# A decode layer on one core: attention's chain one step deeper, the projection's first heads split inside attention's last steps, and the last low part of x ahead of the rotary angles

## The edit

- In attention, step g transposes the probabilities of g-3 (was g-2) and multiplies those of g-4 (was g-3) with the values. `values_new`, `spread_new` and `keep_o` come a step later, and so does the release of a value buffer (`v_free`: first scores of step 5, was step 4). The release of the key buffer stays in the last step.
- The high parts of the output projection's first two weight tiles and of the first two heads' outputs are made between ScalarE's last steps of attention, and TensorE no longer waits for the last group's output to be stored before it starts on head 0. Weight block 14 is loaded when the last probabilities are transposed, ahead of the small tables.
- At the start, the low part of x's last quarter is made ahead of the angles (`positions`, `lower_x`, `angles`). TensorE waits for the angles and the sines at the third and fourth tile of block 1, where their PSUM banks are taken, instead of before block 1. ScalarE copies two value tiles and splits half of block 2 before it takes the sines.

The diff:

```diff
--- before.py
+++ after.py
@@ -527,6 +527,9 @@
                         load_kv(bb * 2 + par, par)
 
                 load_w(h, 15)
+                sp.wait_ge(new_turned, QUADS * (h + 1))
+                sp.sem_inc(sp_past, 1)
+                load_w(h, 14)
                 sp.wait_ge(o_done, QUADS * (h + 1))
                 sp.sem_inc(sp_past, 1)
                 with sp.If(h < 1):
@@ -536,7 +539,6 @@
                                      (svec[:, 7, :], bass.AP(rows_d.tensor, 6 * NSTATE, [[0, P], [1, NSTATE]])),
                                      (svec[:, 9, :], bass.AP(rows_d.tensor, 7 * NSTATE, [[0, P], [1, NSTATE]]))]:
                         sp.dma_start(dst, src).then_inc(space_in, 16)
-                load_w(h, 14)
                 with sp.If(h < 1):
                     sp.dma_start(dft.rearrange("p r c n -> p (r c n)"), dft_d).then_inc(dft_in, 16)
                 sp.dma_start(xD, xT_d[:, ds(h * HT, HT)].rearrange("(c p) t -> p c t", p=P))\
@@ -759,13 +761,19 @@
                     act.wait_ge(misc_in, 16 * NMISC)
 
                     nc.scalar.activation(gain[:, 0:1], dls[:, 1:2], ACT.Exp, scale=-1.0).then_inc(gain_ready, 1)
+                for m in range(2, TILES):
+                    store_v(0, m)
+                for c in range(2):
+                    upper(2, c)
+                with act.If(h < 1):
                     act.wait_ge(ang_ready, 1)
                     nc.scalar.activation(trig[:, 0:512], angs, ACT.Sin).then_inc(trig_ready, 1)
                     nc.scalar.activation(trig[:, 512:1024], angc, ACT.Sin).then_inc(trig_ready, 1)
-                for m in range(2, TILES):
-                    store_v(0, m)
+                for c in range(2, KC):
+                    upper(2, c)
                 for n in range(KU):
-                    upper(2 + n // TILES, n % TILES)
+                    if n >= TILES:
+                        upper(3, n % TILES)
                     squares(n)
                     if n < 2:
                         store_v(0, n)
@@ -842,9 +850,9 @@
 
                         nb, u = (b, 1) if g == 0 else ((b + 1) % HB, 0)
                         upper_q(u, nb * (HQ * SEQ) + u * GU * D)
-                    if g % GU == 1 and not (first and g < GU):
+                    if g % GU == 2 and not (first and g < GU):
                         spread_new(b if g > GU else b - 1, int(g < GU))
-                    if g % GU == 0 and not first:
+                    if g % GU == 1 and not first:
                         keep_o(b - 1, g // GU)
                     if g == 3 and not last:
                         mask_of(b + 1, 1 - par)
@@ -879,13 +887,8 @@
                             step(bb * 2 + 1 + n, 1 - n, g, False)
                 for g in range(HK):
                     step(HB - 1, 1, g, False, True)
-                spread_new(HB - 1, 1)
-                keep_o(HB - 1, 0)
-                keep_o(HB - 1, 1)
-
-
-                act.wait_ge(ot_read, QUADS * (h + 1))
-                for head in range(HQ):
+
+                def upper_w(head):
                     n, a = head // 4, head % 4
                     if a == 0:
                         act.wait_ge(w_in[n % SLOTS], h * w_count(n) + w_landed(12 + n))
@@ -893,8 +896,26 @@
                         act.wait_ge(parts_used, h * HQ + head - 2)
                     nc.scalar.activation(whi[:, a, :], slot(n % SLOTS)[:, a, :], ACT.Copy)\
                         .then_inc(whi_ready, 1)
-                    nc.scalar.activation(ohi[:, a, :].rearrange("p (b t) -> p b t", b=HB),
+
+                def upper_o(head):
+                    if head == 0:
+                        act.wait_ge(ot_read, QUADS * (h + 1) - 1)
+                    if head == HQ // 2:
+                        act.wait_ge(ot_read, QUADS * (h + 1))
+                    nc.scalar.activation(ohi[:, head % 4, :].rearrange("p (b t) -> p b t", b=HB),
                                          oT[:, :, head, :], ACT.Copy).then_inc(ohi_ready, 1)
+
+                upper_w(0)
+                upper_w(1)
+                keep_o(HB - 1, 0)
+                upper_o(0)
+                spread_new(HB - 1, 1)
+                upper_o(1)
+                keep_o(HB - 1, 1)
+                for head in range(HQ):
+                    if head >= 2:
+                        upper_w(head)
+                        upper_o(head)
                     if head == 7:
                         with act.If(h < 1):
 
@@ -980,6 +1001,10 @@
                     for m in range(TILES):
                         if n == 1:
                             pe.wait_ge(out_ready, KC * (h + 1))
+                            if m == 2:
+                                pe.wait_ge(ang_ready, 1)
+                            elif m == 3:
+                                pe.wait_ge(trig_ready, 2)
                         elif n > 1:
                             pe.wait_ge(swp_ready, h * NQK + i * (4 * TILES) + (n - 2) * TILES + m + 1)
                         tile(n, m, bank(m), i)
@@ -1004,7 +1029,6 @@
                                               start=False, stop=(c == KC - 1))
                         if c == KC - 1:
                             mm.then_inc(proj_ready, 1)
-                pe.wait_ge(trig_ready, 2)
                 whole_block(1)
                 whole_block(2, after=TILES - LAG)
                 with pe.Fori(0, 2) as i:
@@ -1049,7 +1073,7 @@
                     q = slice(a * D, (a + 1) * D)
 
                     mm = nc.tensor.matmul(PS[:, at:at + mid], q_hi[:, u, q], hi[:, 0:mid], start=True, stop=False)
-                    if g == GU and not first:
+                    if g == GU + 1 and not first:
 
                         mm.then_inc(v_free, 1)
                     nc.tensor.matmul(PS[:, at + mid:at + LK], q_hi[:, u, q], hi[:, mid:LK], start=True, stop=False)
@@ -1073,7 +1097,7 @@
                     for c in range(4):
                         mm = nc.tensor.transpose(PS[:, 2048 + c * P:2048 + (c + 1) * P],
                                                  prob(g % PRING)[:, c * P:(c + 1) * P], ident)
-                        if c == 0 and g == HK - 3:
+                        if c == 0 and g == HK - 4:
 
                             mm.then_inc(k_free, 1)
                     mm.then_inc(pt_ready, 1)
@@ -1085,7 +1109,7 @@
                         pe.wait_ge(spread_ready, GU * (h * QUADS + b * UNITS + u))
                     nc.tensor.transpose(PS[:, 2560:2688], prob_new[:, u, :], ident).then_inc(new_turned, 1)
 
-                def values(b, par, g, first):
+                def values(b, par, g):
                     s = h * STEPS + b * HK + g
                     gg = g % HK
                     u, a = gg // GU, gg % GU
@@ -1095,11 +1119,11 @@
 
                         less = 16 if par == 0 else 0
                         pe.wait_ge(v_in[par], h * (n_in * HB // 2 - less) + (b - par) * (n_in // 2) + n_in - less)
-                    if a == 0 and not (first and g < 2 * GU):
-
-                        pe.wait_ge(ot_read, h * QUADS + b * UNITS + u - 1)
+                    hb = b if g >= 0 else b - 1
+                    if a == 0 and isinstance(hb, int) and hb == 0:
+                        pe.wait_ge(v_read, h * (2 * TILES) + TILES + 3 + u)
                     elif a == 0:
-                        pe.wait_ge(v_read, h * (2 * TILES) + TILES + 3 + u)
+                        pe.wait_ge(ot_read, h * QUADS + hb * UNITS + u - 1)
                     pe.wait_ge(pt_main, s + 1)
                     at = 512 * (6 + u) + a * D
                     for c in range(4):
@@ -1107,9 +1131,9 @@
                                               probT[:, g % 2, c * P:(c + 1) * P], start=(c == 0 and a == 0), stop=False)
                     mm.then_inc(pv_done, 1)
 
-                def values_new(b, par, u, first):
-
-                    if first and u == 0:
+                def values_new(b, par, u):
+
+                    if isinstance(b, int) and b == 0 and u == 0:
                         pe.wait_ge(spread_clear, h + 1)
                         pe.wait_ge(first_vnew_in, 16 * (h + 1))
                     pe.wait_ge(spread_ready, GU * (h * QUADS + b * UNITS + u + 1))
@@ -1119,18 +1143,18 @@
                 def attend(b, par, first, start=0):
                     for g in range(start, HK):
                         scores(b, par, g, first)
-                        if not (first and g < 2):
-                            turn_probs(b, g - 2, first)
-                            if g == 5:
+                        if not (first and g < 3):
+                            turn_probs(b, g - 3, first)
+                            if g == 6:
                                 turn_new(b, 0, first)
-                            elif g == 1:
+                            elif g == 2:
                                 turn_new(b - 1, 1, False)
-                        if not (first and g < 3):
-                            values(b, par, g - 3, first)
-                        if g == 7:
```

(44 more changed lines are left out.)

## The computation

```python
def _L0_cond_ref(x, Wq, Wk, Wv, Wo, q_norm_w, k_norm_w, k_cache, v_cache, block_table, cache_seqlens):
    # HQ 32 heads, HK 8 key heads, D 128; a cache of 16 pages of 32 tokens for each sequence
    q = _rope(_rmsnorm(einsum('bsd,ed->bse', x, Wq).reshape(bsz, seqlen, HQ, D), q_norm_w), pos)
    k = _rope(_rmsnorm(einsum('bsd,ed->bse', x, Wk).reshape(bsz, seqlen, HK, D), k_norm_w), pos)
    v = einsum('bsd,ed->bse', x, Wv).reshape(bsz, seqlen, HK, D)
    k_all = concatenate([k_cache[block_table].reshape(bsz, 512, HK, D), k], axis=1)
    v_all = concatenate([v_cache[block_table].reshape(bsz, 512, HK, D), v], axis=1)
    scores = where(valid, einsum('bqhd,bkhd->bhqk', q, repeat(k_all, 4)) * SCALE, -1e30)
    o = einsum('bhqk,bkhd->bqhd', softmax(scores), repeat(v_all, 4))
    return einsum('bse,de->bsd', o.reshape(bsz, seqlen, HQ * D), Wo)
...
    x = x + _L0_attn_ref(_L0_cond_ref(x, ...), ...)        # a causal convolution of length 512
    x = x + _L0_ffn_ref(_L0_cond2_ref(x, ...), ...)        # two dense layers with low-rank parts
```

## The kernel as it stood

| | |
|---|---|
| median of 3 runs | 1270.46 us (1269.95 to 1273.42) |
| profiled execution, its own time | 1272.64 us |
| its span | 1270.7 us |
| TensorE (PE) busy | 1234.1 us, 97% |
| VectorE (DVE) busy | 810.5 us, 64% |
| ScalarE (ACT) busy | 809.2 us, 64% |
| GpSimd (POOL) busy | 753.3 us, 59% |
| granted TensorE clock, mean | 0.999 |
| read from HBM | 203.33 MB |

### Profiler output for the unedited kernel

How to read it: one execution, slowest core, us unless ns; L and a number is a source line. 1 busy time by engine, 2 the same in 40 slices (tenths; PEclk the granted TensorE clock), 3 DMA queues, 4 the chain that set the end, 5 groups by cost and what they waited for, 6 DMA issues and landing times.

```text
span 1270.7 us, 28683 instructions
## 1 busy us (share of the span) xinstructions
PE 1234.1 (97%) x7378; PEld 1033.0 (81%) x7378; DVE 810.5 (64%) x1725; ACT 809.2 (64%) x2258; POOL 753.3 (59%) x884
## 2 busy tenths in 40 slices
PE   6999999999999998999999999999999999999998
PEld 5778888899989986866777888888899998978756
DVE  5876666766766777962339766666676776655422
ACT  5676677778888874432336666778787888653320
POOL 3444467888888884433223433778888888754330
PEclk9999999999999999999999999999999999999999
DMA  6343288999999955406144242899999999434300
GB/s 229 123 134 119 96 229 227 227 232 242 237 234 234 233 139 180 145 1 199 42 161 138 96 153 90 243 217 234 226 241 239 224 234 241 108 115 145 91 32 34
DMA packets 147978, 214.82 MB, mean 169 GB/s; under 512 B 24949, under 2 KB 119479, under 8 KB 142136
## 3 DMA queue, kind: packets, MB, share of 16 engines
q1 hardware_dynamic: 130568, 204.86, 59.8%
q10 hardware_dynamic: 17328, 9.04, 2.4%
HBM read 203.33 MB, written 10.49 MB: 168 GB/s over the span
## 4 chain that ended last, share of the span: by engine, by line
PE 77%; SPq 10%; DVE 4%; issue 4%; ACT 2%; DMA 2%; ACTq 0%; DVEq 0%
PE PS L1106 14%; PE PS L1074 7%; PE PS L969 5%; PE PS L975 5%; PE PS L971 5%; PE PS L1171 4%; PE PS L1162 4%; PE PS L1168 4%; SPq L479 4%; SPq L464 4%; PE PS L1116 4%; PE PS L1213 2%; PE PS L955 2%; PE PS L1039 2%; PE PS L1041 2%
## 5 line engine op out<-in xcount | busy, mean ns | idle before, releaser
L622 POOL TENSOR_TENSOR kv_parts<-kv,k_hi 128x544 fp32r<-128x544 f32 x192 | 258.2, 1345 | 46.7 <-ACT k_hi L798 42.8
L1106 PE MATMUL PS<-probT,kv 128*128 128x128 f32 x2048 | 271.2, 275 | 5.2 <-DMA kv<-in_vpages 3.7
L1106 PEld LDWEIGHTS PS<-probT,kv 128*128 128x128 f32 x2048 | 248.8, 192 | 7.2 <-issue 5.9
L582 POOL TENSOR_TENSOR ring_parts<-ring,kv_parts 128x512 fp32r<-128x512 f32 x96 | 127.1, 1328 | 214.9 <-ACT kv_parts L685 186.8
L1594 DVE COPY probT<-PS 128x512 f32<-128x512 f32 x256 | 175.5, 686 | 3.1 <-PE PS L1074 3.1
L839 ACT ACTIVATE ring<-ring,smin 128x544 f32<-128x544 f32 x192 | 143.7, 748 | 39.4 <-DVE smin L1588 37.8
L1588 DVE CUSTOM_DVE_ANT_0 ring<-PS,mask,rq 128x544 f32<-128x544 f32 x192 | 149.8, 780 | 21.0 <-PE PS L1062 13.7
L798 ACT ACTIVATE k_hi<-kv 128x544 fp32r<-128x544 f32 x192 | 125.9, 657 | 56.8 <-PE PS L1062 50.5
L644 POOL TENSOR_TENSOR ring_parts<-ring,kv_parts 128x512 fp32r<-128x512 f32 x64 | 86.2, 1352 | 99.1 <-ACT kv_parts L894 99.1
L610 POOL TENSOR_SCALAR ring<-ring,rinv 128x512 f32<-128x512 f32 x192 | 133.3, 694 | 0.0
L1627 DVE TENSOR_TENSOR qo_parts<-qo,kv_parts 128x512 fp32r<-128x512 f32 x64 | 86.6, 1362 | 58.0 <-ACT kv_parts L896 55.2
(11 more groups left out here) (219 smaller groups left out, 2782.4 us busy)
## 6 DMA issues: line engine op xcount, KB each, us to landing
kv<-in_kpages SPq DMA_DIRECT2D x512, 128.0 KB, 2.6
kv<-in_vpages SPq DMA_DIRECT2D x512, 128.0 KB
ring<-in_w SPq DMA_DIRECT2D x44, 1024.0 KB, 5.1
v_new<-kv ACTq DMA_DIRECT2D x16, 256.0 KB, 4.3
k_new<-kv ACTq DMA_DIRECT2D x16, 256.0 KB, 2.3
kv<-k_new SPq DMA_DIRECT2D x32, 128.0 KB, 2.4
kv<-v_new SPq DMA_DIRECT2D x32, 128.0 KB
kv<-in_xT SPq DMA_DIRECT2D x8, 256.0 KB, 5.2
```

Source lines behind the costliest of these rows:

```text
L622: nc.gpsimd.tensor_tensor(kbuf_lo(par)[:, :, g, :], kbuf(par)[:, :, g, :], k_hi[:, e % 2, :].rearrange("p (j t) -> p j t", t=PSIZE), ALU.s ...
L1106: mm = nc.tensor.matmul(PS[:, at:at + D], vbuf(bpar)[:, c, gg * D:(gg + 1) * D], probT[:, g % 2, c * P:(c + 1) * P], start=(c == 0 and a = ...
```

## Measured

Run time stayed within half a per cent, down by 0.4%.

The kernel after the change takes 1268.3 us (median of 20 runs, 1265.61 to 1271.15). The kernel before, run beside it, takes 1273.26 us (20 runs, 1269.95 to 1279.29). The ratio is 0.996, with a 95% interval of 0.995 to 0.997: faster by 5 us, where 10.2 us were forecast, and above the range of the prediction (1255.5 to 1266.0 us). The forecast started from the 1270.46 us of the first three runs, so that 2.8 us of its distance to the measured time are that base. The profiled executions have spans of 1270.7 us before and 1265.5 us after.

A forecast was written before the change was run, and what follows sets the result against it. TensorE was taken to bound nearly all of the kernel, busy 1234.1 of 1270.7 us, leaving idle time at three joins to win. Joins 6.0, start 3.7 and value pages 0.5 made 10.2 us: 1260.2 us, range 1255.5 to 1266.0.

The forecast's parts named there:

- What was forecast for the joins: Both ends of attention: TensorE's 5.8 us of waits for first split heads shrink to about 0.3 us; 6.0 us in sum.
- 0.5 us for the deeper order: Attention's end: one more step covers the chain from last scores to last transposed probabilities, perhaps 0.5 us.
- 1.5 us of waits for VectorE's low parts: Ends of attention: most of TensorE's 1.5 us wait for the first split heads' low parts was to go.
- What was forecast for the start: Kernel start: 3.2 us wait for x's last low part plus about 1.9 us of slow groups; 3.7 of 5.1 us stay.
- a cost of 1.4 us in the first half: Start: not all 5.1 us stay, since VectorE's rotation of the first key tiles moves up less than TensorE.
- The slow groups behind the old wait: Start: weight loads slow after the wait, 1.59 us against 0.87 us later; about 1.9 us over two or three groups.
- What was forecast for attention itself: Inside attention: first value pages, needed a step later, may give 0.5 us.
- the strongest way to slower: Attention's streaming: keys 0.5 us late cost 14 us over 28 sequences, less 10 gained: 1274.5 us; chance of slower 0.03.

## Review

### Why the change won 5 us and not 10

**The main cause of the 5 us is that the output projection's first heads are split inside attention's last steps.** Before, TensorE stood 2.1 us at each of the two joins for ScalarE's first high part, 2.7 us lay between the starts of attention's last product and of head 0, and the first three products of head 0 then took 1.7 us from start to start (0.4 us of it a wait for GpSimd), where the next three took 0.7 us. After the change 0.1 us lies between the two starts. With this part alone on the kernel before, the time is 0.9959 of it (0.9943 to 0.9975); with this part alone taken out of the kernel after, the wait of 4.3 us in two pieces is back and the ratio is 0.9992 (0.9982 to 1.0001), where the whole change has 0.996 (0.995 to 0.997). So this part gives the whole of the measured gain, and the new start and the deeper order of attention together add nothing that the timed runs resolve.

The forecast of 10.2 us was 6.0 (joins) + 3.7 (start) + 0.5 (attention). By the traces of the kernel before and the kernel after, 5.2 us came as 4.4 - 1.5 + 2.3.

**What was forecast for the joins: 6.0 us, of them 0.5 us for the deeper order. The gaps went as forecast, and 4.4 us came** (2 x 2.6 us of gaps, 0.8 us in the second half's heads, less 1.6 us in the first half's). The 0.5 us is not seen: with the first heads' parts alone and the old depth, head 0 follows attention's last product just as closely. And the forecast read 1.5 us of waits for VectorE's low parts as waits at the joins. In the trace before, these three waits lie at 491.9, 495.4 and 498.9 us, in the first half alone, 8 to 15 us behind the start of head 0, each after a piece of VectorE's work on the small tables for the convolution. The first of them (timeline of PE, before):

```profile
491.85 0.50 PE L1171 MATMUL PS<-qo_parts,kv_parts 128*128 128x512 f32 x1 [0.55 <-DVE qo_parts L1627]
```

So the forecast left out that work, and it is where the missing part went. TensorE starts on head 0 some 4.5 us earlier, but the small tables are loaded only when attention's last group is done. VectorE, which does its first work on them right after head 1's low part, waits for them. The timeline of DVE in the kernel after (L1658 makes a head's low part, L1372 is the first work on the tables):

```profile
479.31 0.69 DVE L1658 TENSOR_TENSOR qo_parts<-qo,kv_parts 128x512 fp32r<-128x512 f32 x1 [0.76 <-ACT kv_parts L905]
485.86 0.28 DVE L1372 TENSOR_SCALAR kv<-consts,kv 64x128 f32<-64x128 f32 x1 [5.85 <-DMA kv<-in_rows]
...
488.08 0.69 DVE L1658 TENSOR_TENSOR qo_parts<-qo,kv_parts 128x512 fp32r<-128x512 f32 x1
```

VectorE is idle 5.85 us, and head 2's low part comes at 488.08 us, for which TensorE waits 2.8 us; the granted clock from 478 to 500 us is 0.92. Before the change VectorE's wait for the tables was 1.52 us (the same view, before), and TensorE was late enough to wait only 0.55 us:

```profile
488.57 0.95 DVE L1343 TENSOR_SCALAR kv<-consts,kv 64x128 f32<-64x128 f32 x1 [1.52 <-DMA kv<-in_rows]
```

With the first heads' parts alone on the kernel before, TensorE's wait for a low part is 3.0 us. By the traces the lower clock is nearly all of the 1.6 us lost in the first half's heads: with the whole start part undone TensorE waits the same 2.8 us, the clock of that stretch is 1.00, and the 32 heads take 99.8 us instead of 101.3 us (99.7 us before). With VectorE's first table work after head 3's low part, and the later pieces behind it, TensorE's wait is 0.3 us, the clock of that stretch 1.00, and the kernel takes 0.9927 of the kernel before (0.9905 to 0.9949).

**What was forecast for the start: that 3.7 us of some 5.1 us would stay. This is the step that failed, and by sign.** These traces give 0.7 us won in the first half and 2.2 us lost in the second. Over eight traces, the loss in the second half is there in each of the four with the start as changed (142.5 or 142.6 us from block 1 to attention's first scores, against 140.1 to 140.4 us with ScalarE's old order), and the win in the first half is not resolved (first scores at 165.4 to 166.0 us, against 165.2 to 166.1 us with the old start).

TensorE does start block 1 5.4 us earlier (20.0 instead of 25.4 us), as the forecast had it. But what sets its pace behind that is a chain over ScalarE and VectorE: the sines, the rotary tables that VectorE makes of them, the squares of the key tiles, VectorE's rotation, the norm, and the first transposes, which TensorE takes in order between its products. The forecast saw this chain and took it as a cost of 1.4 us in the first half. It is larger, and it has two forms.

In the first half ScalarE's new order puts two value copies and two high parts ahead of the sines. VectorE stands idle for the sines, and its first rotation comes 1.6 us later than before, while TensorE moved forward by 5.4 us. The timeline of DVE in the kernel after, and then before (L1517 and L1487 make the rotary tables, L1535 and L1505 are the first step of a rotation):

```profile
26.70 4.97 DVE L1517 SCALAR_TENSOR_TENSOR kv<-trig,normw 128x256 f32<-128x256 f32 x8 [4.45 <-ACT trig L771]
31.70 0.69 DVE L1535 TENSOR_TENSOR kv<-PS,kv 128x512 f32<-128x512 f32 x1
```

```profile
22.24 2.76 DVE L1487 SCALAR_TENSOR_TENSOR kv<-trig,normw 128x256 f32<-128x256 f32 x8
30.14 0.69 DVE L1505 TENSOR_TENSOR kv<-PS,kv 128x512 f32<-128x512 f32 x1 [5.13 <-ACT prob L721]
```

The four tiles then follow each other without waits, so that the norm, for which TensorE's transposes wait, begins at 42.72 us and before at 44.47 us: 1.8 us earlier. TensorE's waits between 18 and 70 us add up to 5.5 us and were 5.2 us before. The slow groups behind the old wait, which the forecast counted as won, only moved: the granted clock is 1.00 up to 30 us and 0.94 from 30 to 60 us, and was 0.94 and 1.00.

In the second half there is nothing to be won, as ScalarE's order stands in the loop over both halves. ScalarE's new order has four high parts, where the old one has one, ahead of the first squares, which come at 659.87 us, and at 656.56 us with the order put back. A table load of ScalarE takes 1.28 us of these 3.3 us: it fell into idle time before the change (642.93 us), and falls between two high parts after it (657.52 us), though the second half takes no sine.

With ScalarE's order alone put back, TensorE's wait for the normed keys in the second half is 0.6 instead of 3.1 us, the first half's norm begins at 41.84 us and its first scores come at 164.5 us, and the kernel takes 0.9936 of the kernel before (0.9922 to 0.9949), which is clear of the whole change's 0.996 (0.995 to 0.997). With the whole start part undone the ratio is 0.9951 (0.9938 to 0.9965). That excludes a gain of 3.7 us from the start part, which would have put it at 0.999; the loss of some 2 us is shown by the traces alone, as the timed intervals overlap. What remains in the first half with the old order of ScalarE and the early low part, waits of 3.8 us in all for high parts of weights between 18 and 70 us, was not tested further.

The Trainium skill's page "ScalarE activation tables: per-element evaluation and per-set limits", section "Table sets in the compiler and the runtime", says that the back end places table loads block by block. The trace agrees: the load moved with the end of the conditional block around the sines, and runs also in the half that skips it.

A second thing went with VectorE's delay in the first half. Its eight products for the rotary tables took 2.76 us before and 4.97 us after, from 26.70 us on, with a pair of GpSimd's low parts running from 28.65 to 31.39 us; with ScalarE's order put back they run from 23.07 us, GpSimd's next low part starts at 28.18 us, behind them, and they take 2.77 us. The Trainium skill's page "SBUF — State Buffer", section "Who interferes with whom", says that a VectorE instruction with two SBUF inputs contends with a GpSimd instruction that reads SBUF. The trace agrees: the first six of the eight products take 0.42 us each, and the last two, which start at 28.72 and 30.16 us beside GpSimd's, take 1.5 us each. No run here moved GpSimd's work alone, so its share of the loss is not measured.

**What was forecast for attention itself: 0.5 us, from value pages that are needed a step later. 2.3 us came by the two traces** (1.2 and 1.1 us), and the waits for value pages, 3.7 us before, are gone. But part of that is not the depth: with the first heads' parts alone, where attention has its old order, the second half's attention was 1.1 us quicker too (315.1 instead of 316.2 us), with 3.8 us of waits for value pages. New waits for GpSimd's low parts of the keys take 2.5 us, where they took 0.5 us. How much the depth itself is worth was not resolved by the timed runs: with the heads' parts but the old depth and the old start the ratio is 0.9959, with the deeper order added 0.9951, and the intervals overlap. From first scores to last product the six traces with the deeper order have 313.4 to 315.5 us in the two halves, the two traces without it 315.1 to 316.2 us, on average 314.7 and 315.5 us: 1.6 us over both halves as an estimate from few traces.

**What was named as the strongest way to slower, keys that arrive too late because values are released a step later, did not happen.** TensorE gained in attention. In the last sequences values are issued 19.26 us apart, and before 19.18 us, so the cycle kept its length. (The forecast had the release 2.2 us later; one step is 2.4 us, an eighth of the cycle.) The timeline of the DMA queue in the kernel after:

```profile
428.42 7.37 SPq L479 DMA_DIRECT2D kv<-in_vpages  x16
437.35 8.12 SPq L464 DMA_DIRECT2D kv<-in_kpages  x16
...
447.68 7.34 SPq L479 DMA_DIRECT2D kv<-in_vpages  x16
```

### What to carry to other kernels

Before an engine is let go earlier, follow each of the other chains that it meets next: here TensorE came 5.4 us earlier into a stretch whose pace ScalarE and VectorE set, and 4.5 us earlier onto tables whose load still begins only when attention is done. Look also for what stands behind a wait before counting it to a join: the 1.5 us for low parts lay 8 to 15 us further on and belonged to other work. Work that is put ahead on an in-order engine delays all that stands behind it, and in a loop it does so in every pass, also in those with nothing to win. Where a kernel has several changes at once, take the gains from the stretches between fixed points of two traces: the total of 5 us hid 3.8 us of losses. A third trace shows which of these differences are the change's: the 2.2 us in the second half's projection came back in every trace, the 0.7 us of the start in none for sure.

### What the runs showed of the hardware

Ending a conditional block later on ScalarE moved an activation table load of 1.28 us out of idle time (ScalarE waited 12.1 us there) and into the critical chain of a pass that never takes the branch. The granted clock of TensorE can fall behind a wait, and then the wait costs more than its length: in the kernel after, behind the wait of 2.84 us at 44.5 us, groups of four products took 1.80 and 1.91 us instead of 1.07 us; behind the wait of 2.77 us at 488.8 us the products started 0.43 us apart instead of 0.23 us, with a granted clock of 0.50 (1.2 GHz, the lower level) from 489 to 492 us. It did not fall behind every such wait: after a wait of the same 2.77 us, with the start part undone, the clock stayed at 1.00 and the 32 heads took 99.8 us instead of 101.3 us. So two traces with equal waits can differ by 1.5 us.
